# Layer 1's rotary sums move from GpSimd to VectorE

**Profile.** The page is one execution under the profiler, slowest core; times in us unless marked ns, Lnnn a source line. Parts: engine busy times, 40 slices in busy tenths (PEclk is TensorE's granted clock), DMA queues, the critical chain, the costliest instruction groups (busy, mean ns, idle before and its releaser), DMA issues. The chain is left out here.

```text
span 4365.3 us, 67132 instructions
## 1 busy us (share of the span) xinstructions
PE 3201.5 (73%) x22126; PEld 2039.6 (47%) x22126; DVE 2678.4 (61%) x8367; ACT 1890.4 (43%) x5232; POOL 1028.6 (24%) x1265
## 2 busy tenths in 40 slices
PE   5888888567888888876686766777767667667656
PEld 3554555334555555553443444434445445445444
DVE  4756666136666665664566555656666767767666
ACT  1644554124445444443233332333356555645635
POOL 1433443034334443320000000000022112213203
PEclk9999999779999999997787787878889788888878
DMA  2000000210000000000000000000000000000000
GB/s 93 3 4 3 3 5 3 101 49 4 3 4 4 2 4 4 4 1 37 1 0 0 0 0 0 0 0 0 1 4 1 4 4 1 4 4 1 4 4 4
DMA packets 21407, 39.96 MB, mean 9 GB/s; under 512 B 2172, under 2 KB 16541, under 8 KB 19928
## 3 DMA queue, kind: packets, MB, share of 16 engines
q1 hardware_dynamic: 18792, 31.82, 2.1%
q0 software_dynamic: 2304, 4.37, 0.4%
HBM read 27.86 MB, written 8.68 MB: 8 GB/s over the span
## 5 line engine op out<-in xcount | busy, mean ns | idle before, releaser
L682 POOL TENSOR_TENSOR prob<-prob,rsum 128x512 f32<-128x512 f32 x512 | 521.8, 1040 | 828.4 <-DVE rsum L617 827.3
L530 PE MATMUL banks<-probT,bigC 128*64 128x256 f32 (+1 forms) x3072 | 396.2, 378 | 150.5 <-DVE probT L628 80.4
L492 PE MATMUL banks<-bigB,bigA 64*128 64x256 f32 (+1 forms) x3072 | 416.7, 393 | 78.5 <-ACT prob L718 32.4
L604 DVE TENSOR_REDUCE nmax<-banks 128x4 f32<-128x1024 f32 x256 | 313.3, 1224 | 126.2 <-PE banks L492 125.9
L530 PEld LDWEIGHTS banks<-probT,bigC 128*64 128x64 f32 x3072 | 199.2, 138 | 335.2 <-ACT probT L739 194.3
L492 PEld LDWEIGHTS banks<-bigB,bigA 64*128 64x128 f32 x3072 | 258.2, 196 | 203.7 <-issue 65.6
L718 ACT ACTIVATE prob<-banks,nmax,tiny 128x256 f32<-128x256 f32 x512 | 284.2, 565 | 70.2 <-DVE nmax L611 66.1
L739 ACT ACTIVATE probT<-banks 128x512 f32<-128x512 f32 (+1 forms) x384 | 213.8, 557 | 186.7 <-PE banks L509 186.4
L718 ACT ACTIVATE prob<-banks,nmax 128x256 f32<-128x256 f32 x512 | 237.9, 477 | 123.7 <-DVE nmax L604 123.6
L628 DVE COPY probT<-banks 128x512 f32<-128x512 f32 (+1 forms) x384 | 246.7, 642 | 48.5 <-PE banks L509 42.5
L509 PEld LDWEIGHTS banks<-w_const,prob 64*128 64x128 f32 x5632 | 212.3, 142 | 116.8 <-issue 95.6
(11 more groups left out here) (465 smaller groups left out, 6642.4 us busy)
## 6 DMA issues: line engine op xcount, KB each, us to landing
home_l<-in_l1f SPq DMA_DIRECT2D x1, 2321.5 KB, 12.8
bigA<-in_l0f SPq DMA_DIRECT2D x4, 578.0 KB, 4.0
bigB<-in_l0f SPq DMA_DIRECT2D x4, 578.0 KB, 5.7
home_l<-in_l2f SPq DMA_DIRECT2D x1, 2312.0 KB, 9.9
home_l0a<-in_l3a SPq DMA_DIRECT2D x1, 2120.0 KB, 10.2
home_l0a<-in_l0a SPq DMA_DIRECT2D x1, 2048.0 KB, 10.2
slots<-prob SPq DMA_DIRECT2D x2, 1024.0 KB, 6.9
bigC<-rpe_rows SPq DMA_DIRECT2D x1, 2048.0 KB, 7.7
```

Of the source, the lines that this page charges most:

```text
L492: mm = nc.tensor.matmul(bank[2 * (i % 2) + e][:, qc * S:qc * S + keys[qc]], bigA[half(e), c, b * S + qc * P:b * S + qc * P + P], keys_of(c ...
L530: mm = nc.tensor.matmul(bank[6][half(e), q0:S], bigC[:, b * SC + kc, v_col(2 * c + e):v_col(2 * c + e) + HD], probT[:, i % 2, e, kc * S:kc ...
L604: reduced = dve.tensor_reduce(nmax[:, i, :, :], banks[:, 2 * (i % 2):2 * (i % 2) + 2, :] .rearrange("p e (q t) -> p e q t", q=SC), op=ALU. ...
L682: pool.tensor_tensor(v, v, rsum[:, i, e, :].unsqueeze(2).broadcast_to([P, SC, S]), ALU.mult)\
```

**Starting point.**

| | before |
|---|---|
| time, median of 3 runs | 4382.55 us (4374.87 to 4385.07) |
| the profiled execution: its time, its span | 4367.12 us, 4365.3 us |
| TensorE matmul busy | 3201.5 us (73%) |
| VectorE busy | 2678.4 us (61%), 8367 instructions |
| ScalarE busy | 1890.4 us (43%) |
| GpSimd busy | 1028.6 us (24%), 1265 instructions |
| the rotary sums, L670 | 80 instructions on GpSimd, median 1265 ns (64) and 1262 ns (16) |
| the rotary products, L587 | 160 instructions on VectorE, 109.0 us |

**Computes.**

```python
B, S, H = (2, 256, 128)
NQ, NKV, HD, RANK = (16, 4, 64, 8)
def _rope(x, cos_h, sin_h):
    x1, x2 = (x[..., ::2], x[..., 1::2])
    return jnp.concatenate([x1 * cos_h - x2 * sin_h, x1 * sin_h + x2 * cos_h], axis=-1)
...
q = _rope(q, cos_h, sin_h)
k = _rope(k, cos_h, sin_h)
k = jnp.repeat(k, rep, axis=1)
v = jnp.repeat(v, rep, axis=1)
attn = jax.nn.softmax(jnp.einsum('bhqd,bhkd->bhqk', q, k) * ATTN_SCALE, axis=-1)
out = jnp.einsum('bhqk,bhkd->bhqd', attn, v)
```

**Change tried.** The sum of a pair's two products is now issued by VectorE directly behind the take of the "second" item, after a wait for that take. GpSimd's loop keeps only the scaling of the probabilities (and the side job). The semaphore that tells of a finished sum keeps its counts.

```diff
@@ take_item (VectorE) @@
                             dve.scalar_tensor_tensor(out=rope[0 if what == "first" else 1][job % 4], in0=src, scalar=factor,
                                                      in1=items[n][4], op0=ALU.mult, op1=ALU.mult).then_inc(taken_dve, 1)
+                            if what == "second":
+                                dve.wait_ge(taken_dve, sum(not on_act(m) for m in range(n + 1)))
+                                dve.tensor_tensor(dst, rope[0][job % 4], rope[1][job % 4], ALU.add).then_inc(added, 1)
@@ GpSimd @@
-                    def add_rope(n):
-                        job = sum(items[m][1] == "second" for m in range(n))
-                        pool.wait_ge(taken_dve, sum(not on_act(m) for m in range(n + 1)))
-                        pool.tensor_tensor(items[n][2], rope[0][job % 4], rope[1][job % 4], ALU.add).then_inc(added, 1)
-
...
-                    for n in range(lead):
-                        if items[n][1] == "second":
-                            add_rope(n)
                     for i in range(n_it + 1):
                         if i >= 1:
                             normalise(i - 1)
-                        for n in step_items[i]:
-                            if items[n][1] == "second":
-                                add_rope(n)
                         if side is not None:
                             side.gpsimd(pool, i)
```

**After the run.** New time over old: 1.0057, so slower.

| | before | after |
|---|---|---|
| time, median | 4382.9 us (4374.87 to 4385.07, 4 runs) | 4406.04 us (4404.46 to 4408.63, 4 runs) |
| ratio, 95% interval | | 1.0057 (1.0039 to 1.0074) |
| the profiled execution: its time, its span | 4367.12, 4365.3 us | 4408.63, 4406.6 us |
| VectorE busy | 2678.4 us | 2738.5 us |
| GpSimd busy | 1028.6 us | 931.2 us |

The change costs 23 us. So I compare calls, not spans, and time each of the eight from its own matmuls; in the kernel before they lie between 934.6 and 1910.7 us.

A forecast was written before the change was run, and what follows sets the result against it. It took GpSimd to set only when queries are ready, and VectorE's chain of maxima to use up the waits saved: 0 to +0.25 us a call, 0 to +2 us over eight, so 4383 us, no change, range 4371 to 4391 us.

The forecast's parts named there:

- I put an add at 0.69 us with its wait: Each of a call's ten rotary sums moved to VectorE: 0.69 us with its wait, 6.9 us of new VectorE work a call.
- only about 0.8 us earlier: Third row maximum on VectorE: with five adds ahead of it, it comes only about 0.8 us earlier.
- used up by the fourth maximum: Next two adds delay the takes that free bank 7 by about 0.8 us, using up the gain by the fourth maximum.
- The waits removed: TensorE's waits for sums: about 0.35 us gained ahead of the first scores, the third scores' 1.26 us wait gone entirely.
- The late sums: After the fourth maximum: next two maxima each 0.2 to 0.3 us later, absorbed at the seventh, where VectorE waits 1.51 us.
- The way down: Faster rival: adds fit VectorE's idle time, most of the 21.0 us returns, say 14 us, for 4369 us; chance 0.17 faster.
- The way up: Slower rival: a full 0.25 to 1.2 us a call on VectorE's chain of maxima, up to 4392 us; chance 0.18 slower.

**Why the prediction was wrong.**

It forecast 4383 us, no change, within 4371 to 4391 us; measured were 4406.04 us, a ratio of 1.0057 to the kernel before.

**The main cause.** Two of a call's ten sums begin on VectorE while GpSimd scales probabilities, and take 1.46 us instead of 0.69. They stand where VectorE has no idle time left, so TensorE waits 3.27 us for a PSUM bank instead of 0.78 us, and in seven of eight calls its granted clock falls to 0.50 behind that wait. With GpSimd's first two scalings of a call held back behind the sums, and all ten sums still on VectorE, all sums took 0.69 us, the wait was 1.74 us and the kernel took 4379.53 us beside 4379.7 us of the kernel before. That cause is shown for the 18.3 us that a launch loses between the first and the last scores of the calls. Behind the last scores a further 9.9 us are low clock behind unchanged waits, and why there is more of it stays open; 4.9 us are won ahead of the first scores.

**The step that failed: "I put an add at 0.69 us with its wait".** The time was right for eight sums in ten and for an undisturbed one, but was read from an addition with one input in PSUM. The sum has both inputs in SBUF, and GpSimd's scaling reads SBUF as well. The length came from that meeting: the sum ended 0.55 us after GpSimd's instruction each time, with 1.46 us beside a scaling and, in a version with three sums back on GpSimd, 1.12 us beside a sum of GpSimd. The Trainium skill, in "SBUF — State Buffer", section "Who interferes with whom", says that a VectorE instruction with two SBUF inputs contends with a GpSimd instruction that reads SBUF, and that the port pair they share is an exclusive lock; the trace agrees with its 1.46 us for 0.69.

**The third row maximum: "only about 0.8 us earlier".** It came 11.95 us after the first scores for 11.97 before, because one long sum stands ahead of it. With GpSimd's scalings held back and no long sum left it came at 11.19 us, 0.78 us earlier counted from the first scores. The prediction counts five adds ahead of this maximum; the trace has six, two of them ahead of the first scores. So the walk came close to the right place with one add too few, and what missed was the price of an add beside GpSimd.

**The gain "used up by the fourth maximum".** The prediction let what is won at the waits be lost again by then, but no more. It was overdrawn: the fourth maximum came 19.6 to 20.5 us after the first scores in seven calls and 19.07 in one, for 17.75 before. With the scalings held back it came at 17.54 us: without the long sums the gain would have been used up but for 0.2 us, as forecast.

**TensorE's clock stood nowhere in the sum.** I priced VectorE's lateness at one for one. A kernel that made the fourth scores three times and so kept TensorE at work in the 3.27 us, with VectorE's chain unchanged, had the scores behind the wait at 1.13 to 1.14 us instead of 1.75 to 2.08 and took 4395.3 us, a ratio of 1.0042 for 1.0057. The two intervals (1.0026 to 1.0059 and 1.0039 to 1.0074) overlap, so the size comes from the timelines: 7.7 us of a launch between first and last scores, a third of the 23 us, and the 9.9 us behind the last scores come on top. The Trainium skill's "TensorE: Matmul & The Clock Gate", section "What's actually happening", tells of two levels only, 1.2 and 2.4 GHz; the granted 0.50 and 1.00 agree.

**The waits removed.** The prediction let the wait ahead of the first scores shrink by 0.35 us and the one ahead of the third vanish. Both happened, the first by more: 0.62 us (0.74 for 1.36); the 1.26 us ahead of the third scores are gone.

**The late sums.** The prediction put each of the next two maxima 0.2 to 0.3 us later and let the seventh, which waits for TensorE, absorb the lateness. At full clock this came close, and the lateness was absorbed. From the fourth maximum to the last scores a later call takes 41.5 us in both kernels, though two of the changed kernel's sums stand there; the fifth maximum came 0.16 us later behind the fourth and the sixth no later still. At the low clock the same stretch took up to 42.0 us. With the last six sums on GpSimd instead of the middle three, the kernel took 4363.73 instead of 4373.07 us, but of this only 0.6 us a call belong to a sum, that of query 5, which stands ahead of the fourth maximum and meets GpSimd; the rest between first and last scores goes with low clock in five calls.

**The rival forecast.** The way down, 14 us because the adds fit into VectorE's idle time, is the size that a version with only the first four sums of a call on VectorE reached: 4363.73 us beside 4379.7 us, a ratio of 0.9959. It needed the six sums for which TensorE did not wait to stay on GpSimd. The way up was put at 4392 us at most, as a pure chain of maxima; the meeting with GpSimd and the clock took it 14 us further.

**What to carry to other kernels.**

Before an elementwise operation with two SBUF inputs goes to VectorE, look at what GpSimd does in that very stretch: the price is the one beside a running GpSimd, and moving the work off GpSimd does not help if its other work stays and lands there. Ordering the two engines by a wait ahead of GpSimd's first two scalings took the ratio to the kernel before from 1.0057 to 1.0010 here. Move only the instances that somebody waits for: four sums of ten on VectorE made the kernel 0.4% faster, all ten 0.6% slower. And where a change lengthens an idle time of TensorE, take the matmuls behind it at the low clock as a possible part of the price.

**What the runs showed of the hardware that was not expected.**

The granted clock was lost behind waits shorter than the 3.27 us too: five of eight calls had slow scores behind a wait of 1.72 us (with one of 0.78 us some 5 us ahead of it), three had none behind the same waits, and behind a wait of 1.74 us one call in eight did. Behind the 3.27 us itself one call in eight kept the full clock. So one kernel's calls differ in this among themselves, and a single call or trace does not give the price.

VectorE's instructions that read PSUM kept their length beside GpSimd. In the changed kernel's layer 1 calls 72 of the 128 row maxima begin while GpSimd works, and all 128 take 1.21 to 1.23 us; the products take 0.66 to 0.69 us beside GpSimd as elsewhere. Of the 80 sums, which read two SBUF tiles, the 16 that begin while GpSimd works are the 16 long ones.
